# Transposes of y in halves between output groups, four FFN units of one token half first, and row sums one key tile later

### Which function is being tuned?

```python
# x: (2, 4096, 2048) float32, 16 heads of 128
x = x + LN(attn(LN(x)) @ wo.T + bo)           # q, k, v with bias, softmax over 4096 keys
h = silu(LN(x) @ W1.T) * (LN(x) @ W3.T)       # 8192 hidden units
x = x + LN(fwht(h) @ W2.T)                    # Walsh-Hadamard transform along the hidden axis
```

### What does the change do?

`turn` and `turned` handle two of the four blocks of a token tile. In the output projection a half is issued behind the groups dc = 1 and dc = 3, where before all four blocks came behind dc = 3. The FFN begins with units (0,0), (1,0), (2,0), (3,0) and then the other token half of the same four; tiles 6 and 7 are turned in halves, behind a unit's Hadamard matmul and between the gate and the linear part of the next unit. The row sums are issued at t = 2 and 7 in place of 1 and 6, and reciprocals and biased outputs also follow one key tile later.

```diff
-UP = [(0, 0), (1, 0), ("T", 6), (2, 0), ("T", 7), (0, 1), (1, 1), (2, 1)]
-UP += [(g, hh) for g in range(3, NGH - 2) for hh in range(2)]
-UP += [(NGH - 2, 0), (NGH - 1, 0), (NGH - 2, 1), (NGH - 1, 1)]
-UNITS = [u for u in UP if u[0] != "T"]
+UNITS = [(0, 0), (1, 0), (2, 0), (3, 0), (0, 1), (1, 1), (2, 1), (3, 1)]
+UNITS += [(g, hh) for g in range(4, NGH - 2) for hh in range(2)]
+UNITS += [(NGH - 2, 0), (NGH - 1, 0), (NGH - 2, 1), (NGH - 1, 1)]
+TURN_BEHIND = {1: (NT - 2, 0), 2: (NT - 1, 0)}
+TURN_INSIDE = {2: (NT - 2, 1), 3: (NT - 1, 1)}
...
 # TensorE, attention
-                        if h > 0 and t in (1, 6):
-                            sums(h - 1, t // 6)
+                        if h > 0 and t in (2, 7):
+                            sums(h - 1, t // 7)
...
-                def turn(i):
+                def turn(i, half):
                     e.wait_ge(s_yn, i + 1)
-                    for jb in range(4):
+                    for jb in (2 * half, 2 * half + 1):
...
 # TensorE, output projection, inside "for dc in range(4)" after, behind it before
                         project_out(i, dc, k % 6, 0, NH)
-                    if i >= 2:
-                        if i == 2:
-                            e.wait_ge(s_oev, 4)
-                        turn(i - 2)
+                        if i >= 2 and dc % 2 == 1:
+                            if i == 2 and dc == 1:
+                                e.wait_ge(s_oev, 4)
+                            turn(i - 2, dc // 2)
...
 # TensorE, FFN: behind the gate (w == 0) and behind the Hadamard matmul
+                        if w == 0 and n in TURN_INSIDE:
+                            turn(*TURN_INSIDE[n])
                     if n > 0:
                         hadamard(n - 1)
-                    n += 1
+                    if n in TURN_BEHIND:
+                        turn(*TURN_BEHIND[n])
...
 # ScalarE
-                        if h > 0 and t in (7, 13):
-                            biased(h - 1, t // 13)
+                        if h > 0 and t in (8, 14):
+                            biased(h - 1, t // 14)
...
-                        turned(i - 2)
+                        turned(i - 2, 0)
+                        turned(i - 2, 1)
...
                 hadamard_out(0)
-                turned(NT - 2)
+                turned(NT - 2, 0)
+                silu(2)
+                turned(NT - 2, 1)
                 root(ln_y(NT - 1))
                 second_norm(NT - 1)
-                silu(2)
                 hadamard_out(1)
-                turned(NT - 1)
-                for n in range(3, len(UNITS)):
+                turned(NT - 1, 0)
+                silu(3)
+                turned(NT - 1, 1)
+                hadamard_out(2)
+                for n in range(4, len(UNITS)):
...
 # VectorE
-                        if h > 0 and t in (1, 2, 3, 4, 7, 8, 9, 10):
-                            k, u = h - 1, t - 1 if t < 5 else t - 3
+                        if h > 0 and t in (2, 3, 4, 5, 8, 9, 10, 11):
+                            k, u = h - 1, t - 2 if t < 6 else t - 4
...
-                        if h == NH and t == 10:
+                        if h == NH and t == 11:
                             break
```

More of the change, by code:

```diff
@@ L632, in _ @@
                 e.wait_ge(s_oev, 4 * NT - 1)
[L633 to L637, removed]
+                for n, (g, hh) in enumerate(UNITS):
                     e.wait_ge(s_w13[g % 4], 16 * (g // 4 + 1))
@@ L678, in _ @@
                     if j == 3:
-                        hadamard(n - 1)
+                        hadamard(len(UNITS) - 1)
                 e.wait_ge(s_sil, len(UNITS))
@@ L823, in second_norm, with turned @@
                                  bias=st[:, b + 29:b + 30], scale=st[:, b + 28:b + 29]).then_inc(s_yn, 1)
-                def turned(i):
+                def turned(i, half):
                     y3 = yT[:, :].rearrange("p (j n) -> p j n", n=SP)
-                    for jb in range(4):
+                    for jb in (2 * half, 2 * half + 1):
                         q = 4 * i + jb
```

### What did one profiled run look like?

One profiled execution on the slowest core, in us unless ns is written; L12 is line 12 of the kernel. 1 busy time (PEld: TensorE's weight loads), 2 busy tenths in 40 slices (PEclk: granted clock), 3 DMA queues, 4 the chain that ended last, 5 costly groups with the idle time before them and its releaser, 6 DMA issues.

```text
span 3056.9 us, 46107 instructions; the slowest of 8 cores (3050.8 to 3056.9 us)
## 1 busy us (share of the span) xinstructions
PE 2974.7 (97%) x16192; PEld 1558.3 (51%) x16192; DVE 1447.7 (47%) x1872; ACT 1015.1 (33%) x1789; POOL 118.7 (4%) x221
## 2 busy tenths in 40 slices
PE   5899999999999999999989999999999999999998
PEld 4646556465665646556434444444444444444443
DVE  6855564756556465664877321421531422830023
ACT  3664453635445363453744311111111111000011
POOL 1100000000000000000100000000000000001000
PEclk9999999999999999999999999999999999999999
DMA  8810100201011010100664434334343343555558
GB/s 133 129 32 18 29 18 5 39 11 32 18 22 25 5 32 18 30 17 5 125 141 138 97 71 82 69 73 80 69 77 75 69 81 62 96 107 100 93 123 194
DMA packets 74233, 201.79 MB, mean 66 GB/s; under 512 B 34208, under 2 KB 37280, under 8 KB 62752
## 3 DMA queue, kind: packets, MB, share of 16 engines
q0 software_dynamic: 31248, 151.53, 28.9%
q1 hardware_dynamic: 42768, 47.32, 5.4%
HBM read 326.75 MB, written 23.59 MB: 115 GB/s over the span
## 4 chain that ended last, share of the span: by engine, by line
PE 92%; DVE 4%; issue 1%; DMA 1%; ACT 1%; DVEq 0%; POOL 0%; ACTq 0%; POOLq 0%
PE ps L650 29%; PE ps L425 14%; PE ps L440 13%; PE ps L661 10%; PE ps L554 7%; PE ps L497 7%; PE ps L710 4%; PE ps L432 3%; PE ps L579 3%; DVE st L903 1%; DVE ACC L954 1%; DMA xin<-x_all 1%; PE ps L630 1%; PE ps L448 1%; DVE hid L1037 0%
## 5 line engine op out<-in xcount | busy, mean ns | idle before, releaser
L650 PE MATMUL ps<-yT,W 128*128 128x512 bf16 x4096 | 906.2, 379 | 0.9 <-ACT yT L830 0.9
L954 DVE TENSOR_TENSOR ACC<-ACC,PT 128x1024 f32<-128x1024 f32 x480 | 585.9, 1221 | 389.6 <-ACT PT L782 383.2
L782 ACT ACTIVATE PT<-ps 128x512 bf16<-128x512 f32 x1024 | 555.7, 595 | 641.1 <-PE ps L497 628.2
L650 PEld LDWEIGHTS ps<-yT,W 128*128 128x128 bf16 x4096 | 400.9, 98 | 484.9 <-issue 3.0
L425 PE MATMUL ps<-xnT,WK 128*128 128x512 bf16 x2048 | 510.9, 379 | 1.1 <-ACT KT L723 1.1
L440 PE MATMUL ps<-WV,xnT 128*128 128x256 bf16 x4096 | 491.6, 273 | 0.0
L440 PEld LDWEIGHTS ps<-WV,xnT 128*128 128x128 bf16 x4096 | 400.6, 98 | 94.3 <-issue 0.2
L1028 DVE TENSOR_TENSOR HP<-SIL,ps 128x512 bf16<-128x512 bf16 x128 | 88.0, 688 | 625.2 <-PE ps L650 619.0
L661 PE MATMUL ps<-W,hid 128*128 128x512 bf16 x1536 | 332.5, 379 | 4.1 <-DVE hid L1038 4.1
L425 PEld LDWEIGHTS ps<-xnT,WK 128*128 128x128 bf16 x2048 | 200.5, 98 | 240.7 <-issue 2.3
L497 PE MATMUL ps<-QT,KT 128*128 128x512 bf16 x1024 | 306.4, 379 | 4.8 <-ACT PT L782 3.7
(11 more groups left out here) (70 smaller groups left out, 1343.9 us busy)
## 6 DMA issues: line engine op xcount, KB each, us to landing
W<-w POOLq DMA_DIRECT2D x64, 1024.0 KB, 8.7
W<-w POOLq DMA_DIRECT2D x56, 512.0 KB, 5.4
xin<-x_all POOLq DMA_DIRECT2D x32, 512.0 KB, 7.5
WV<-wv POOLq DMA_DIRECT2D x8, 1024.0 KB, 10.7
WK<-wk POOLq DMA_DIRECT2D x16, 512.0 KB, 6.1
WQ<-wq POOLq DMA_DIRECT2D x16, 512.0 KB, 5.1
WO<-wo POOLq DMA_DIRECT2D x16, 512.0 KB, 16.5
XR<-x_all SPq DMA_DIRECT2D x8, 1024.0 KB, 8.5
```

Source lines behind the costliest of these rows:

```text
L650: last = e.matmul(bank(2 * w + n % 2), W13[g % 4][:, (w * NJ + kj) * 128:(w * NJ + kj + 1) * 128], yT[:, kj * SP + hh * 512:kj * SP + (hh ...
L782: e.activation(PT[n % 3][:, hh * 512:(hh + 1) * 512], bank((2 * n + hh) % 3), AF.Exp, bias=EXP_SHIFT, scale=EXP_SCALE).then_inc(s_exp, 1)
L954: e.tensor_tensor(ACC[:, :], PT[(n - 1) % 3][:, :] if t == 0 else ACC[:, :], PT[n % 3][:, :], ALU.add).then_inc(s_acc, 1)
```

### What were the times without the change?

| what | value |
|---|---|
| median of 3 runs | 3057.28 us (3056.51 to 3057.45) |
| the profiled execution, its own time | 3058.52 us |
| its span, slowest core (core 5) | 3056.9 us |
| spans of the 8 cores | 3050.8 to 3056.9 us |
| granted TensorE clock, mean of a core | 0.998 to 0.999 of full speed |
| TensorE busy | 2974.7 us (97%) |
| VectorE busy | 1447.7 us (47%) |
| ScalarE busy | 1015.1 us (33%) |
| transposes of YN on TensorE (L448) | 1600.4 to 1707.5 us |

### Did it help?

New time over old: 1.0083, so slower.

The changed kernel takes 3085.18 us (median of 4 runs), the kernel before beside it 3056.9 us. By these medians it is 28 us slower, a quotient of 1.0091. The ratio on record is 1.0083, with a 95% interval of 1.0049 to 1.0117, which is 15 to 36 us.

What follows compares the result with a forecast made beforehand. The prediction took TensorE, busy 97% of the span, as the bound: 3057.3 us plus 19.3 net from projection and FFN start, minus 4.5 in attention, gives about 3072 us, range 3063 to 3079.

Steps and rivals of the forecast that it cites:

- YN would come some 11.9 us after the last group of the tile one further on: Output projection: VectorE computes tile i-2's residual only behind tile i-1's rows, so YN completes 11.9 us after that projection group's end.
- TensorE would wait some 4 us a tile: Output projection: TensorE reaches the early transposes about 7.5 us after that end and waits some 4 us for YN.
- A period of about 19.2 us: Output projection: a row tile takes about 19.2 us in place of 15.74, with 0.6 and 6.9 us after the wait.
- the forecast 23 us: Output projection: the end of its last group moves by 23 us, with half of the last transposes now before it.
- 17 us for five tiles: Output projection: the longer period, about 19.2 us in place of 15.74, costs 17 us over five tiles.
- 4 us for the first: Output projection: the first turned tile gives about 4 us more.
- 3.7 us back at the FFN's start: FFN's start: YN of tile 7 is ready before the next unit; halves spread about units 2 and 3 return about 3.7 us.
- 4.5 us back in attention: Attention: row sums a tile later remove most of TensorE's 5.6 us of waits for LO, an estimated 4.5 us.
- The way to the other side, no wait for YN and 3046 us: Projection: YN's chain shortens or is met later; waits between transposes (5.8 us) and for LO go; about 3046 us; faster 0.06.

### Why the prediction had the direction and the cause right and the size too small

The main cause of the 28 us is that the first half of the transposes of a token tile is asked for, in the output projection, after two of the four groups of the tile two further on, when its second norm YN is not yet written. With only this place put back the kernel took 3050.5 us, against 3084.8 us with it and 3056.9 us before; with only this place changed it took 3092.05 us. The cost has two parts: the waits themselves, 29.1 us in seven places, six of them in the projection (27.7 us), and 10.8 us of half-speed work behind those six.

- **YN would come some 11.9 us after the last group of the tile one further on.** Right. VectorE took that group out from 1603.62, and YN was complete at 1615.14 (1613.05 and 2.09), 11.5 us later; the residual is still ordered behind the rows of the next tile. Asking earlier did not make it come earlier.
- **TensorE would wait some 4 us a tile.** Nearly right: 4.5 to 4.9 us, since two groups and half the transposes take 7.4 us.
- **A period of about 19.2 us.** This is the step that failed. It priced the matmuls behind the wait at the full clock, 6.9 us for two groups. The period shown is 20.95 us, with 1.01 us for eight transposes and 8.20 us for 32 matmuls; over the five periods of core 6 the mean is 21.2 us. With matmuls put into the idle time the mean was 19.46 us, near the forecast; the projection then took 25.4 us more than before, where 23 us were forecast, and with TensorE idle it took 36.1 us more. The missing term is the clock: 10.7 us by these two times, 10.8 us by adding up the transposes and matmuls behind the six waits. A further 1.7 us are half-speed matmuls behind a wait of 2.2 us for OT, the attention output that the projection reads, which the kernel before has too, but on this core without slow matmuls; the row below shows 96 matmuls in 22.57 us, where full speed gives 20.9. What is left of the 36.1 us, 23.6 us, is within 1 us of the forecast 23 us, which held the waiting alone. (The forecast's own terms are 17 us for five tiles and 4 us for the first; the half of the transposes that moves ahead of the last group is 0.6 us more, so 21 to 22 us are worked out.)

```profile
1566.89 22.57 PE L581 MATMUL ps<-WO,OT 128*128 128x512 bf16 x96 [0.30 <-DVE OY L1006]
```

- **What the clock did.** Within a run of TensorE work it was at 2.4 GHz; after 4.5 us of idleness the next matmuls started 0.43 us apart, twice the 0.216 us of full speed, which is the level of 1.2 GHz, and it rose again within the same 32 matmuls. The Trainium skill's page "TensorE: Matmul & The Clock Gate", section "What's actually happening", says that an idle array falls from 2.4 to 1.2 GHz and comes back after sustained work; this trace agrees, with 427 ns against 216 ns. The prediction could have had this term from the trace of the kernel before. At its start, on core 5, TensorE waited 2.52 us for an input tile; the 16 matmuls of L440, the projection to V, behind the transposes took 3.26 us where 16 others took 1.91, and the granted clock from 43 to 45 us was 0.50:

```profile
41.00 1.05 PE L448 MATMUL ps<-ident,xin 128*128 128x128 bf16 x16 [2.52 <-DVE xin L940]
41.89 3.26 PE L440 MATMUL ps<-WV,xnT 128*128 128x256 bf16 x16
...
53.11 1.91 PE L440 MATMUL ps<-WV,xnT 128*128 128x256 bf16 x16
```

```profile
43.00:45.00 2.00, 2.00 (x12) 1.38 (x10) 2.00 (x4) 0.57 (x2) 0.13 (x1) 0.50 1.01 156
```

- **3.7 us back at the FFN's start.** Right in kind, smaller: from the last matmul of the projection to the last of the FFN's gate and linear parts it was 2.8 us less (1.3 to 3.2 us over the eight cores). The prediction saw no wait here, since it compared YN of tile 7 with the start of the unit behind all four blocks. But the first half is now asked for earlier: it waits 1.3 us for YN, and the 16 matmuls behind it took 5.10 us in place of 3.62 us:

```profile
1734.33 0.85 PE L450 MATMUL ps<-ident,YN 128*128 128x128 bf16 x8 [1.33 <-ACT YN L824]
...
1734.96 5.10 PE L649 MATMUL ps<-yT,W 128*128 128x512 bf16 x16
```

- **4.5 us back in attention.** Right: the projection began 3.9 us earlier on core 6, 6.0 us earlier on the mean of the eight cores, and the waits of the row sums for LO fell from 5.6 to 1.1 us. The wait of two row sums for the reciprocals stayed (3.4 us before, 3.9 us after).
- **The way to the other side, no wait for YN and 3046 us.** It did not come about in the change, since YN was waited for in each tile. Where the wait in the projection was taken away, by both halves behind the fourth group, the time was 3050.5 us, some 6 us of gain where 11 us had been named; 3.7 of the 5.8 us between the transposes stayed there.

Put together for core 6: 36.1 us more in the projection, 3.9 us less in front of it and 2.8 us less in the FFN make 29.4 of the 29.5 us by which its span grew. The forecast had 23, 4.5 and 3.7 us for these, a growth of 14.8 us. So 13.1 of the 14.6 us by which it fell short on core 6 lie in the projection, 12.5 of them in the clock, and 1.5 us in the smaller gains.

What stays open: the share of the row sums and of the FFN's order was read from the traces and from the two together (about 6 us with the projection put back), not from a run with either alone. It is also open why the wait of 2.2 us for OT was followed by half speed on seven cores of the changed kernel and on only one (core 2) of the kernel before.

### What carries over to other kernels?

An instruction moved forward in the stream of the limiting engine pays only if its input is there at the new place: take the producer's end, relative to something that moves with the schedule, and compare it with the new moment of asking, here 11.5 us against 7.4 us. Where the answer is a wait of some microseconds on TensorE, add a term for the work behind it that runs at half speed; in this kernel it was 1.3 to 2.9 us for each wait of 4.5 to 4.9 us, 11 us on top of about 24 us. Splitting the transposes into halves did no harm by itself here: with the first half one group later the kernel took 3053.5 us in place of 3084.8 us.

### What did the runs show of the hardware that was not expected?

- Work of no use can pay: 120 matmuls more, put where TensorE had been idle 4.5 us at a time, made the kernel 10.7 us faster, since the granted clock between 1590 and 1710 us went from 0.90 to 1.00.
- How much work runs at half speed behind an equal wait varies: in the changed kernel, after waits of 4.5 to 4.9 us, the first 32 matmuls took 8.60, 8.20, 7.97, 9.54, 8.76 and 8.32 us on core 6, against 7.07 us. Nor does the fall come at a fixed place: behind the fifth wait the eight transposes still took the 0.61 us of full speed, and the matmuls after them were slow.
- Short waits had both outcomes. With the first half one group later, the waits in the projection were 1.1 to 1.4 us, six on each core, and behind none of them was a matmul slow (16 took 3.62 us). The one wait of 1.33 us for YN of tile 7 in the FFN was followed by half speed on all eight cores of that kernel (4.9 to 5.3 us for 16), on six of the changed kernel, and on one of the kernel with both halves behind the fourth group. Which of the waits before it made the difference is not shown.
